# A graph network's attention pipeline staggered by steps, its messages unrolled with early index loads, and a dense copy in its output

## What was changed

In attention the stages of each engine get larger lags, the one-hot matrices get six buffers in place of three, and the order within the steps of ScalarE and TensorE changes. In messages the windowed path is written out with `straight_pipeline`; `send`, `recv` and `y` have four buffers, `h3_parts` three, the weights four PSUM banks in place of two, and the index loads come from a program of their own. In the output ScalarE copies each tile from stride 8 to a dense tile, and TensorE reads that. The path for wide groups keeps its loop; the parts of the diff that only touch it are cut.

```diff
@@ -654,7 +654,7 @@
...
-        near = s.sb("near", [P, 3, U, P])
+        near = s.sb("near", [P, 6, U, P])
@@ -697,8 +697,8 @@
...
             def load_records(g):
                 n = g % 4
-                after(sync, place_ready, g - 3)
                 if g >= 4:
+                    sync.wait_ge(place_ready, g - 3)
                     sync.wait_ge(gathered[(g - 4) % 3], 16 * U * ((g - 4) // 3 + 1))
@@ -710,7 +710,7 @@
...
             if windowed:
-                straight_pipeline(groups, [(0, load_records), (1, load_window)])
+                straight_pipeline(groups, [(0, load_records), (2, load_window)])
@@ -754,7 +754,7 @@
...
             if windowed:
-                straight_pipeline(groups, [(0, gather_sorted), (2, add_window)])
+                straight_pipeline(groups, [(1, gather_sorted), (5, add_window)])
@@ -809,8 +809,8 @@
...
                 dve.wait_ge(place_ready, g + 1)
-                after(dve, summed, g - 2)
-                dve.tensor_tensor(near[:, g % 3, :, :], w["iota_f"][:, :].unsqueeze(1).to_broadcast([P, U, P]),
+                after(dve, summed, g - 5)
+                dve.tensor_tensor(near[:, g % 6, :, :], w["iota_f"][:, :].unsqueeze(1).to_broadcast([P, U, P]),
@@ -833,7 +833,7 @@
...
             if windowed:
-                straight_pipeline(groups, [(1, score_edges), (0, find_near), (1, weigh_values)])
+                straight_pipeline(groups, [(3, score_edges), (0, find_near), (3, weigh_values)])
@@ -872,7 +872,7 @@
...
             if windowed:
-                straight_pipeline(groups, [(1, window_exponentials), (2, copy_window), (0, copy_turned)])
+                straight_pipeline(groups, [(1, copy_turned), (3, window_exponentials), (4, copy_window)])
@@ -891,7 +891,7 @@
...
-                    last = pe.transpose(ps_turned[g % 2][:, u * P:(u + 1) * P], near[:, g % 3, u, :], w["ident"][:, :])
+                    last = pe.transpose(ps_turned[g % 2][:, u * P:(u + 1) * P], near[:, g % 6, u, :], w["ident"][:, :])
                 last.then_inc(turned, 1)
@@ -906,12 +906,12 @@
...
-                    last = pe.matmul(ps_window[g % 2], near[:, g % 3, u, :], m[:, g % 2, u, :],
+                    last = pe.matmul(ps_window[g % 2], near[:, g % 6, u, :], m[:, g % 2, u, :],
...
             if windowed:
-                straight_pipeline(groups, [(2, add_window), (1, spread_queries), (0, turn_near)])
+                straight_pipeline(groups, [(2, spread_queries), (1, turn_near), (4, add_window)])
@@ -1164,14 +1164,15 @@
...
-        send = s.sb("send", [P, 2, U], I32)
-        recv = s.sb("recv", [P, 2, U], I32)
+        send = s.sb("send", [P, 4, U], I32)
+        recv = s.sb("recv", [P, 4, U], I32)
...
-        y = s.sb("y", [P, 2, U, 4])
-        h3_parts = s.sb("h3_parts", [P, 2, U * P])
+        y = s.sb("y", [P, 4, U, 4])
+        h3_parts = s.sb("h3_parts", [P, 3, U * P])
@@ -1191,10 +1192,10 @@
...
-        ps_w = [s.ps(f"ps_w{n}", [P, 4 * MUL]) for n in range(2)]
+        ps_w = [s.ps(f"ps_w{n}", [P, 4 * MUL]) for n in range(4)]
...
-        idx_in = [s.sem(f"idx_in{b}") for b in range(2)]
-        parts_in = [s.sem(f"parts_in{b}") for b in range(2)]
+        idx_in = [s.sem(f"idx_in{n}") for n in range(4)]
+        parts_in = [s.sem(f"parts_in{n}") for n in range(3)]
@@ -1232,21 +1230,39 @@
...
-            software_pipeline(sync, tiles, G2, [(0, load)])
-
-        def indices_in(eng, i, b, windowed):
-            eng.wait_ge(idx_in[b], (48 if windowed else 64) * (i + 1))
...
+            def load_indices(g):
+                n = g % 4
+                after(sync, to_y_ready, g - 3)
+                after(sync, dot_ready, U * (g - 3))
+                if g >= 4:
+                    for u in range(U):
+                        sync.wait_ge(gathered[U * (g % 2) + u], 16 * (g // 2 - 1))
+                sync.dma_start(send[:, n, :], dram["src_col"][g, :, :]).then_inc(idx_in[n], 16)
+                sync.dma_start(recv[:, n, :], dram["dst_col"][g, :, :]).then_inc(idx_in[n], 16)
+                sync.dma_start(y[:, n, :, :].rearrange("p u k -> p (u k)"), dram["y"][g, :, :]).then_inc(idx_in[n], 16)
+
+            def load_parts(g):
+                n = g % 3
+                after(sync, weighed, U * (g - 2))
+                sync.dma_start(h3_parts[:, n, :], dram["parts"][g, :, :]).then_inc(parts_in[n], 16)
+
+            if windowed:
+                straight_pipeline(groups, [(0, load_indices), (1, load_parts)])
+            else:
+                software_pipeline(sync, tiles, G2, [(0, load)])
+
+        def indices_in(eng, g):
+            eng.wait_ge(idx_in[g % 4], 48 * (g // 4) + 48)
 
@@ -1260,34 +1276,36 @@
...
-            def add_to_window(i, slot):
-                if slot % U != U - 1:
+            def gather_ahead(k):
+                g, u, n = k // U, k % U, k % G2
+                if u == 0:
+                    indices_in(pool, g)
+                after(pool, prods_ready, k - G2 + 1)
+                pool.indirect_dma_start(node[:, n, :, :].rearrange("p m c -> p (m c)"), None, dram["s_tab"],
+                                        bass.IndirectOffsetOnAxis(ap=send[:, g % 4, u:u + 1], axis=0)).then_inc(gathered[n], 16)
+
+            def add_to_window(k):
+                if k % U != U - 1:
                     return
-                b = slot // U
-                g = 2 * i + b
+                g = k // U
                 pool.wait_ge(sums_ready, 2 * (g + 1))
                 after(pool, scattered, 16 * g)
-                held(pool, passed)
-                first_node = pool.value_load(w["base"][0:1, bass.ds(g, 1)], min_val=0, max_val=w["last_base"])
-                pool.dma_start(dram["msg_cols"][:, bass.ds(first_node * 8, MW)], sums[:, b, :],
+                first_node = pool.value_load(w["base"][0:1, g:g + 1], min_val=0, max_val=w["last_base"])
+                pool.dma_start(dram["msg_cols"][:, bass.ds(first_node * 8, MW)], sums[:, g % 2, :],
                                accum_op=ALU.add).then_inc(scattered, 16)
 
             if windowed:
-                software_pipeline(pool, tiles, G2, [(0, gather), (G2, add_to_window)])
-                pool.wait_ge(scattered, 16 * tiles // U)
+                straight_pipeline(tiles, [(0, gather_ahead), (G2, add_to_window)])
+                pool.wait_ge(scattered, 16 * groups)
...
         def vector_program(dve, windowed):
-            def receivers(i, slot):
-
-                if slot % U:
-                    return
-                b = slot // U
-                g = 2 * i + b
-                indices_in(dve, i, b, windowed)
-                dve.tensor_tensor(place[:, b, :], recv[:, b, :], w["start"][:, bass.ds(g * U, U)],
+            def receivers(g):
+                b, n = g % 2, g % 4
+                indices_in(dve, g)
+                dve.tensor_tensor(place[:, b, :], recv[:, n, :], w["start"][:, g * U:(g + 1) * U],
                                   ALU.subtract).then_inc(place_ready, 1)
@@ -1355,28 +1373,65 @@
...
+            def receivers_ahead(k):
+                if k % U == 0:
+                    receivers(k // U)
+
+            def dots_ahead(k):
+                g, u, j, n = k // U, k % U, k % 2, k % G2
+                dve.wait_ge(gathered[n], 16 * (k // G2) + 16)
+                dve.wait_ge(dot1_ready, k + 1)
+                after(dve, dot_ready, k)
+                dve.scalar_tensor_tensor(out=dot2[:, :], in0=node[:, n, 2, :], scalar=y[:, g % 4, u, 2:3], in1=dot1[:, j, :],
...
+                dve.wait_ge(dot2_ready, k + 1)
+                after(dve, prods_ready, k - 1)
...
+            def products_ahead(k):
+                j, n = k % 2, k % G2
+                dve.wait_ge(weighed, k + 1)
+                after(dve, summed, k - 1)
+                wts = ps_w[k % 4][:, :].rearrange("p (w c) -> p w c", c=MUL)
...
             if windowed:
...
-            receivers_stage = receivers if windowed else shared_receivers
-            software_pipeline(dve, tiles, G2, [(3, receivers_stage), (5, dots), (6, products)])
+                straight_pipeline(tiles, [(3, receivers_ahead), (5, dots_ahead), (6, products_ahead)])
+            else:
+                software_pipeline(dve, tiles, G2, [(3, shared_receivers), (5, dots), (6, products)])
@@ -1393,7 +1448,7 @@
...
             if windowed:
-                software_pipeline(act, tiles, G2, [(4, first_dot), (7, copy_group)])
+                straight_pipeline(tiles, [(4, first_dot_ahead), (7, copy_group)])
             else:
                 software_pipeline(act, tiles, G2, [(4, first_dot), (7, copy_tile)])
@@ -1427,11 +1482,18 @@
...
-            def add_up_window(i, slot):
...
+            def weigh_ahead(k):
+                g, u = k // U, k % U
+                if u == 0:
+                    pe.wait_ge(parts_in[g % 3], 16 * (g // 3) + 16)
+                after(pe, prods_ready, k - 3)
+                parts = h3_parts[:, g % 3, u * P:(u + 1) * P].bitcast(F32R)
```

(101 more changed lines are left out.)

## What the kernel has to compute

```python
h = relu(layernorm(x))
# attention layer
K, Q, V = (h @ Wk + bk), (h @ Wq + bq), (h @ Wv + bv)      # 8 heads of 32
att = exp(einsum('ehd,ehd->eh', Q[src], K[dst]) / sqrt(32))
msg = att / segment_sum(att, src)[src] * V[dst]
x = x + h + mlp(relu(segment_sum(msg, src)))
# message layer
h = relu(layernorm(x))
x0, x1 = h[:, :128] @ W_up0, h[:, 128:] by W_up1           # 4 planes of 128
w1, w2, w3, w4 = split(silu_mlp(edge_attr_8) @ W_mlp4)     # 4 x 128 per edge
s0, s1 = x0[src], x1[src];  y0, y1 = edge_attr_4[:, 0:1], edge_attr_4[:, 1:4]
m0 = concat([w1 * s0 * y0, w4 * einsum('eum,em->eu', s1, y1) / sqrt(3)])
m1 = concat([(w2 * s0)[:, :, None] * y1[:, None, :], w3[:, :, None] * s1 * y0[:, None, :]])
out = linear_out(segment_sum(m0, dst), segment_sum(m1, dst)) / 10
return x + out
```

## The kernel as it stood

| | |
|---|---|
| time, median of 3 | 6845.49 us (6837.68 to 6847.69) |
| profiled execution: its own time, span | 6848.34 us, 6846.8 us |
| granted TensorE clock, mean | 0.817 |
| PE / PEld busy | 65% / 54% |
| DVE / ACT / POOL busy | 50% / 22% / 41% |
| 1500 to 2900 us (attention): PE, DVE, POOL busy | 866, 583, 681 of 1400 us |
| 3900 to 6450 us (messages): PE, DVE, POOL busy | 1888, 1429, 972 of 2550 us |
| 6600 to 6847 us (mostly output): PE, DVE busy | 216, 64 of 247 us |

### Profiler output for the unedited kernel

How to read it: one execution, slowest core, us unless ns; L and a number is a source line. 1 busy time by engine, 2 the same in 40 slices (tenths; PEclk the granted TensorE clock), 3 DMA queues, 4 the chain that set the end, 5 groups by cost and what they waited for, 6 DMA issues and landing times. The chain is left out here.

```text
span 6846.8 us, 89664 instructions
## 1 busy us (share of the span) xinstructions
PE 4483.7 (65%) x21160; PEld 3697.5 (54%) x21161; DVE 3448.2 (50%) x7379; ACT 1524.3 (22%) x3205; POOL 2840.4 (41%) x2761
## 2 busy tenths in 40 slices
PE   0019877306666666666669877777777777777769
PEld 0018544204444444444449766666666666666669
DVE  8987222104444444444448755555555555555542
ACT  0003566301111111111116422222222222222220
POOL 0017777774444444444430133333333333333320
PEclk9999999757777777777779977777777777777789
DMA  1029333105555555555542355555555555555555
GB/s 37 0 71 316 111 99 101 53 1 131 129 128 130 131 128 128 131 129 129 129 108 81 99 131 130 131 133 131 133 131 130 131 134 133 131 130 134 134 139 195
DMA packets 496686, 823.02 MB, mean 120 GB/s; under 512 B 192737, under 2 KB 280994, under 8 KB 496518
## 3 DMA queue, kind: packets, MB, share of 16 engines
q0 software_dynamic: 206976, 541.27, 34.1%
q1 hardware_dynamic: 288038, 279.08, 13.1%
q10 hardware_dynamic: 1504, 0.76, 0.0%
HBM read 553.75 MB, written 267.05 MB: 120 GB/s over the span
## 5 line engine op out<-in xcount | busy, mean ns | idle before, releaser
L1252 POOL DMA_INDIRECT ms_node<-s_tab,ms_send x784 | 846.7, 1080 | 2017.3 <-DMA ms_y<-in_y 1829.6
L1445 PE MATMUL ms_ps_m<-ms_near_y,ms_prods 128*128 128x96 f32 x6272 | 1105.9, 336 | 714.9 <-DVE ms_prods L1356 714.8
L1445 PEld LDWEIGHTS ms_ps_m<-ms_near_y,ms_prods 128*128 128x128 f32 x6272 | 1092.1, 250 | 885.8 <-issue 803.5
L573 POOL DMA_INDIRECT record<-w_record,w_spot x784 | 820.9, 1047 | 679.3 <-POOLq L1659 440.6
L745 POOL DMA_INDIRECT at_rows<-kv_tab,at_record x784 | 776.0, 990 | 249.8 <-issue 249.5
L821 DVE TENSOR_TENSOR at_prod<-at_ps_q,at_rows 128x1024 f32<-128x1024 f32 x196 | 240.1, 1225 | 1133.1 <-PE at_ps_q L902 1124.6
L894 PE MATMUL at_ps_b<-w_ident,at_near 128*128 128x128 f32 x784 | 174.6, 362 | 933.2 <-DVE at_near L813 933.2
L909 PE MATMUL at_ps_b<-at_m,at_near 128*128 128x264 f32 x1568 | 701.5, 623 | 51.8 <-DVE at_m L831 50.0
L894 PEld LDWEIGHTS at_ps_b<-w_ident,at_near 128*128 128x128 f32 x784 | 112.0, 180 | 1011.8 <-DVE at_near L813 1011.8
L1373 ACT ACTIVATE ms_dot<-ms_node,ms_y 128x128 f32<-128x128 f32 x784 | 312.1, 398 | 1525.1 <-DMA ms_node<-s_tab,ms_send 1520.3
L909 PEld LDWEIGHTS at_ps_b<-at_m,at_near 128*128 128x128 f32 x1568 | 448.1, 298 | 221.6 <-DVE at_m L831 114.5
(11 more groups left out here) (170 smaller groups left out, 7848.6 us busy)
## 6 DMA issues: line engine op xcount, KB each, us to landing
msg_sum<-ms_sums POOLq DMA_DIRECT2D x196, 512.0 KB, 7.2
ms_h_parts<-parts SPq DMA_DIRECT2D x196, 256.0 KB, 6.2
att_sum<-at_sums POOLq DMA_DIRECT2D x196, 132.0 KB, 3.2
msg_sum<-w_zeros SPq DMA_DIRECT2D x50, 512.0 KB
ou_tot<-msg_sum SPq DMA_DIRECT2D x50, 512.0 KB, 3.7
parts<-pj_hT_hi SPq DMA_DIRECT2D x98, 256.0 KB, 2.1
parts<-pj_hT_lo SPq DMA_DIRECT2D x98, 256.0 KB, 2.1
at_q_window<-q_tab SPq DMA_DIRECT2D x196, 128.0 KB, 2.7
```

The source lines that it names most:

```text
L573: pool.indirect_dma_start(dram["record"], bass.IndirectOffsetOnAxis(ap=w["spot"][:, t:t + 1], axis=0), w["record"][:, t, :], None).then_in ...
L1252: pool.indirect_dma_start(node[:, slot, :, :].rearrange("p m c -> p (m c)"), None, dram["s_tab"], bass.IndirectOffsetOnAxis(ap=send[:, b, ...
L1445: return pe.matmul(ps_m[b][:, bass.ds(offset + first, PAD + SPAN)], prods[:, j, product, :], places, start=False, stop=(u == U - 1), skip_ ...
```

## Measured

Change in run time: -27.4%.

The changed kernel took 4968.43 us (median of 4 runs, 4963.08 to 4972.82), against 6845.43 us before: a ratio of 0.7259, 95% interval 0.7247 to 0.7272.

What follows compares the result with a forecast made beforehand. Bounds taken: TensorE, GpSimd and DMA in attention, transfers in messages, ScalarE's copies or loads in output. 6845 - 570 - 940 - 50 = 5285, plus 35 us: 5320 us, 8 times in 10 between 5080 and 5650.

Steps and rivals of the forecast that it cites:

- the next bounds: Attention, once the round trip is hidden: TensorE 6.6 us a group, GpSimd 6.4 us, DMA 5.2 us; 7.2 us taken.
- the floor of TensorE: Attention: TensorE needs 6.6 us a group at the granted clock of 0.74.
- The term: Attention: a group falls from about 10.1 to 7.2 us, 196 x 2.9 = 570 us saved.
- 5.0 us of stand-still: Messages: every group waits 5.0 us on the vector engine for its y load; loading four groups ahead removes this.
- the transfers should be the new limit: Messages: transfers bound a group at 9.0 us, from 1.84 MB at 206 GB/s; 9.5 us taken, 940 us saved.
- The 8.9 us that the prediction gave TensorE: Messages: TensorE's floor a group at the full clock, from 10.1 us at a clock of 0.88.
- dense ones leave about 2.7 us a tile: Output: dense operands bring a tile from 3.7 to about 2.7 us, set by ScalarE's copies or loads; 50 us saved.
- All three terms: Savings forecast for the three stages: attention 570 us, messages 940 us, output 50 us.
- 35 us were added for fill: Whole kernel: 35 us added for fill and for adds that wait on each other's landing.
- The low end, 5080 us: Whole kernel: lower edge of the range 5080 to 5650 us, held 8 times in 10.
- The feared other side: Messages: late transfers and slowly fetched straight code make a group 18 us, the kernel about 6950 us; slower given 0.03.

## Looking back

### Why the prediction was wrong

**The cause of the gain.** The kernel went from 6845 to 4968 us because in two of its stages the engines stood idle for a large part of each group, in a round trip from one engine to the next and back, and the change lets each round trip run under other work. Messages gave 1050 us. With the old depth of buffers and the old order of the loads kept, and only the loop written out as straight code, the kernel took 5872.5 us; with the index loads alone put four groups ahead and first in their queue on top of that, 5006.3 us. So the early index loads by themselves can bring 866 us, though two other parts of the change could have brought most of that instead; straight code is worth about 152 us of the messages' length. Attention gave 783 us: the vector engine's waits for the spread queries fell from 1125 to 307 us, and a group from 10.25 to 6.24 us. Which of attention's three edits (the lags, six buffers for the one-hot matrices, the new order within the steps) did it was not tried. The output gave 61 us.

**Attention: right in mechanism, too small in size.** The prediction said that stages one step apart would hide the round trip of turning, copying and spreading, and that GpSimd (6.4 us), TensorE (6.6 us) and DMA (5.2 us) would be the next bounds; it then took 7.2 us a group. The step that failed is the floor of TensorE, together with 0.6 us put on top of it without a row. Measured were 6.24 us. GpSimd issues its four gathers and one add with no pause in 6.22 us, and with one of the four gathers replaced by a plain load that ScalarE issued, a group fell to 5.68 us and the kernel to 4861.0 us. TensorE's 6.6 us was no floor: it had been read at a granted clock of 0.74, and once TensorE stood idle less the clock rose to 0.92 and its busy time fell to 516 / 700 x 6.24 = 4.6 us a group. The term came out at 783 us instead of 570, the largest miss of the sum.

**Messages: the wait was named rightly, the new limit wrongly.** The prediction said that loading indices four groups ahead removes the stand-still, which the run with that part alone shows. Its 5.0 us of stand-still was that of one group; over the stage it was 677 us in 192 waits, 3.5 us each, and 1.8 us a group of waits for the weighing (TensorE's matmuls that make the weights) went with it. The step that failed is "the transfers should be the new limit", at 9.0 us and with a margin 9.5 us. It took 206 GB/s, the rate of the fullest stretch of two microseconds, for a ceiling. The changed kernel moves 216 GB/s over 1200 us of messages and takes 8.58 us a group; with 256 KB more to load in every group it moved 247 GB/s and took 4971.3 us, no longer. What fills the stage now is TensorE, busy 1129 of 1200 us at the full clock (8.1 us a group), with the vector engine at 1046 of 1200 us (7.5 us) close by; which of the two would have to be relieved first was not tried. The 8.9 us that the prediction gave TensorE, its busy time times the mean clock of two groups, were too high as well. The prediction's 14.3 us a group before were read from two groups, where the stage's mean was 13.96; that took 0.3 us a group off the saving, and the group's 8.58 instead of 9.5 us added 0.9.

The Trainium skill, "DMA: Bandwidth & Descriptors", section "Where 436 GB/s comes from", puts the limit of one core's HBM traffic at about 358 GB/s. No stretch of these traces reaches it; the highest slice of a page is 316 GB/s, in the kernel before. By that figure the 1.84 MB of a group are 5.1 us, an estimate, and no bound near 9 us.

**What the prediction did not see.** It treated the late y load as a matter of how early indices are asked for. It was a loop: the index loads stood in SyncE's queue behind a load of 256 KB (`h3_parts`) that waited for a weighing, and that weighing came only after the work that needed the indices. Three edits were each put back alone in the straight kernel of the old depth, which took 5872.5 us: a third buffer for `h3_parts` gave 5071.7 us, four PSUM banks with the weighing a step earlier 5144.8 us, and the early index loads 5006.3 us. With the first two together and no early index loads the kernel took 5092.8 us. Each of the three alone gave at least 728 of the 898 us that all of them gave. The early index loads change the order in the queue along with the ring; what the order alone is worth was not tried.

**Output: right within 11 us.** The prediction said that strided operands fill TensorE and that dense ones leave about 2.7 us a tile. A tile went from 3.81 to 2.56 us. TensorE's own instructions became shorter, at nearly the same granted clock (duration in ns, lowest, median and highest; first the kernel before, then the changed one):

```profile
L1564 PE MATMUL ou_ps_o<-w_wout,ou_tot x800: 342/402/607, 6652.2 to 6842.7; 128*128 128x128 f32 x160
...
L1632 PE MATMUL ou_ps_o<-w_wout,ou_totT x800: 274/275/579, 4838.0 to 4967.0; 128*128 128x128 f32 x160
```

ScalarE's copies (102 of 126 us), TensorE (101 us) and the transfers (busy share 0.86) now lie close together. The vector engine waits most for its stores to land, 74 us in all, which the prediction did not name; what sets the 2.56 us was not tried.

**The sum and the range.** All three terms were short, by 213, 110 and 11 us, and 35 us were added for fill, where the stretches outside the three stages grew by 18. The low end, 5080 us, left room for either of the two large misses but not for both. The feared other side, transfers and fetching of straight code so slow that a messages group takes 18 us, did not come: straight code at the old depth was faster than the loop, 13.18 against 13.96 us a group.

### What to carry to other kernels

When an engine waits for a small load, follow the load back to its issue: here a two-buffer ring of a different, larger load stood in front of it in the same queue and closed a loop of some 13 us a group, and any one of three parts of the change opened it. Gains of parts that open the same loop don't add, so take one away from the whole and put one back alone before saying which did it. For the time after, take each engine's own floor at the clock that it will have when it no longer idles, read waits over the whole stage and not in one group, and take a transfer rate as a ceiling only where more bytes were shown to take more time.

### What the runs showed of the hardware

- The same TensorE work of the whole program was 4484 us busy before and 3581 us after; the mean granted clock rose from 0.817 to 0.946. A part of what removing the wait in messages gave back was the clock: with the old depth in straight code, eight passes took 2.01 us after 5.29 us of idling, and 1.03 us when TensorE had been at work again.
- GpSimd issued 128-row gathers of 2 KB rows some 1.3 us apart over the whole attention stage, never idle for more than 0.6 us, and with one gather fewer a group fell from 6.24 to 5.68 us while the transfers rose from 211 to 231 GB/s.
- The transfers' busy share is no measure of room: it was 0.81 at 216 GB/s and 0.91 at 247 GB/s with the same time, and in a stretch of two microseconds of the kernel before it was 1.02 at 206 GB/s.
